# New orders of work for SyncE, TensorE, ScalarE and VectorE in a four-layer residual network on 8 cores

## The edit

The strings SP_ORDER, PE_ORDER, ACT_ORDER and DVE_ORDER are replaced by others that hold the same pieces, each once. Banks and slots of PSUM follow the new order of TensorE, as before. Apart from them nothing differs. The diff, cut to the heads of the four orders and to the places of the output projection of sample 1 (`bo.0@1`, `bo.1@1`, with `x3`) and of the mixes of sample 2 (`mix.1.0@2`, ...):

```diff
--- before.py
+++ after.py
...
-load.0@1 ahead.1@2 load.1@1 ahead.0@3 ahead.1@3 ahead.0@2 bcw.0@0 sx.0.2@0 bl.0@0 bcw.1@0 cl.0@0 bl.1@0 sx.1.3@0
-cl.1@0 spill@0 bcw.2@0 sx.2.1@0 sx.2.2@0 bl.2@0 load.1@2 sx.2.0@0 bl.3@0 sx.2.3@0 bl.4@0 cl.3@0 load.0@2 cl.2@0 bl.5@0
...
+load.0@1 ahead.0@3 ahead.1@3 ahead.0@2 load.1@1 ahead.1@2 spill@0 bcw.0@0 sx.0.2@0 cl.0@0 bl.0@0 bcw.1@0 sx.1.3@0
+cl.1@0 bl.1@0 bcw.2@0 sx.2.0@0 bl.3@0 sx.2.1@0 load.0@2 sx.2.2@0 sx.2.3@0 bl.2@0 bl.4@0 cl.2@0 bl.5@0 load.1@2 cl.3@0
...
-gm1.0.0@0 gm2.0.0@0 gm1.0.1@0 gm2.0.1@0 wc.0.0@0 wc.2.0@0 wc.1.0@0 wc.0.1@0 wc.1.1@0 wc.0.2@0 wc.1.2@0 wc.2.1@0
-wc.0.3@0 wc.1.3@0 wc.2.2@0 gm1.2.0@0 wc.2.3@0 gm1.0.1@1 gm2.2.0@0 wc.3.0@0 turn.1.0.0@0 turn.1.0.1@0 wc.3.1@0 wc.3.2@0
-turn.1.0.2@0 turn.1.0.3@0 wc.3.3@0 up.1.0.0@0 up.1.0.1@0 up.1.0.2@0 up.1.0.3@0 gm1.2.1@0 down.1.0.0@0 up.1.0.4@0
-gm2.2.1@0 down.1.0.1@0 up.1.0.5@0 gm1.4.0@2 down.1.0.2@0 up.1.0.6@0 up.1.0.7@0 down.1.0.3@0 turn.1.1.0@0 down.1.0.4@0
-turn.1.1.1@0 up.1.0.8@0 gm2.4.0@2 gm1.4.1@2 turn.1.1.2@0 down.1.0.5@0 gm1.5.0@3 gm1.5.1@3 down.1.0.6@0 gm1.0.0@1
-gm2.4.1@2 turn.1.1.3@0 down.1.0.7@0 up.1.1.0@0 gm2.5.1@3 down.1.0.8@0 gm2.5.0@3 up.1.1.1@0 up.1.1.2@0 up.1.1.3@0
-down.1.1.0@0 gm2.0.0@1 down.1.1.1@0 up.1.1.4@0 up.1.1.5@0 down.1.1.2@0 up.1.1.6@0 down.1.1.3@0 down.1.1.4@0 gm2.0.1@1
-down.1.1.5@0 up.1.1.7@0 up.1.1.8@0 down.1.1.6@0 gm1.3.0@0 down.1.1.7@0 down.1.1.8@0 gm2.3.0@0 comb@0 gm1.3.1@0
...
-turn.1.1.1@3 bo.0@1 turn.1.1.2@3 down.1.0.6@3 turn.1.1.3@3 up.1.0.8@3 down.1.0.7@3 yi.3@2 up.1.1.0@3 down.1.0.8@3
-up.1.1.1@3 up.1.1.2@3 bo.1@1 up.1.1.3@3 seed.1.1@3 down.1.1.0@3 gm1.3.0@3 up.1.1.4@3 cen.2@2 down.1.1.1@3 down.1.1.2@3
...
+gm1.0.0@0 gm1.0.1@0 gm2.0.0@0 gm2.0.1@0 wc.0.0@0 wc.2.0@0 wc.1.0@0 wc.0.1@0 wc.1.1@0 wc.0.2@0 wc.0.3@0 wc.2.1@0
+wc.1.2@0 wc.1.3@0 wc.2.2@0 gm1.0.1@1 gm1.2.0@0 wc.2.3@0 gm2.2.0@0 wc.3.0@0 wc.3.1@0 turn.1.0.0@0 turn.1.0.1@0 wc.3.2@0
+turn.1.0.2@0 turn.1.0.3@0 wc.3.3@0 up.1.0.0@0 up.1.0.1@0 up.1.0.2@0 up.1.0.3@0 gm1.2.1@0 gm1.4.0@2 down.1.0.0@0
+up.1.0.4@0 down.1.0.1@0 up.1.0.5@0 gm2.2.1@0 down.1.0.2@0 down.1.0.3@0 up.1.0.6@0 up.1.0.7@0 down.1.0.4@0 turn.1.1.0@0
+turn.1.1.1@0 up.1.0.8@0 gm2.4.0@2 gm1.4.1@2 turn.1.1.2@0 turn.1.1.3@0 down.1.0.5@0 gm1.5.1@3 gm1.5.0@3 down.1.0.6@0
+down.1.0.7@0 up.1.1.0@0 gm1.0.0@1 down.1.0.8@0 gm2.4.1@2 gm2.5.1@3 gm2.5.0@3 up.1.1.1@0 up.1.1.2@0 down.1.1.0@0
+up.1.1.3@0 down.1.1.1@0 gm2.0.0@1 gm1.3.0@0 down.1.1.2@0 up.1.1.4@0 down.1.1.3@0 up.1.1.5@0 up.1.1.6@0 down.1.1.4@0
+up.1.1.7@0 up.1.1.8@0 down.1.1.5@0 down.1.1.6@0 gm2.0.1@1 down.1.1.7@0 down.1.1.8@0 gm2.3.0@0 comb@0 gm1.3.1@0
...
+conv.3.4@3 up.1.0.1@3 v.3@2 conv.2.4@3 bo.0@1 up.1.0.2@3 conv.2.5@3 conv.3.5@3 up.1.0.3@3 seed.1.0@3 gm1.2.1@3
+down.1.0.0@3 down.1.0.1@3 up.1.0.4@3 up.1.0.5@3 down.1.0.2@3 red.6@2 down.1.0.3@3 gm2.2.1@3 red.7@2 up.1.0.6@3 bo.1@1
...
-gp.0.0@0 gq.0.0@0 gv.0.0@0 ga.0.0@0 gn.0.0@0 gp.0.1@0 gq.0.1@0 gv.0.1@0 dist.0@0 ga.0.1@0 gn.0.1@0 relu.0@0 dist.1@0
-relu.1@0 ax@0 gp.4.0@2 ws.0@0 gp.0.1@1 ws.1@0 gp.4.1@2 gp.5.0@3 gq.2.0@0 gv.2.0@0 ws.2@0 ga.2.0@0 gq.0.1@1 gn.2.0@0
-tc.1.0.0@0 tc.1.0.1@0 tc.1.0.2@0 tc.1.0.3@0 gp.0.0@1 ws.3@0 lk.1.0.0@0 lk.1.0.1@0 lk.1.0.2@0 lk.1.0.3@0 gq.2.1@0
-gv.2.1@0 lk.1.0.4@0 ga.2.1@0 gp.5.1@3 gq.4.0@2 lk.1.0.5@0 gn.2.1@0 lk.1.0.6@0 lk.1.0.7@0 tc.1.1.0@0 gv.4.0@2
...
-tc.1.1.3@3 lk.1.0.8@3 x3.0@1 lk.1.1.0@3 edge.1.0@3 lk.1.1.1@3 da.7.0@2 lk.1.1.2@3 lk.1.1.3@3 da.7.1@2 x3.1@1
...
+gp.0.0@0 gp.0.1@0 gq.0.0@0 gv.0.0@0 ga.0.0@0 gn.0.0@0 gq.0.1@0 gv.0.1@0 dist.0@0 ga.0.1@0 gn.0.1@0 relu.0@0 dist.1@0
+relu.1@0 ws.0@0 gp.4.1@2 gp.0.1@1 ws.1@0 gp.0.0@1 gq.0.1@1 gv.0.1@1 gq.2.0@0 gv.2.0@0 gp.4.0@2 ga.2.0@0 gn.2.0@0
+tc.1.0.0@0 ws.2@0 tc.1.0.1@0 tc.1.0.2@0 gp.5.0@3 tc.1.0.3@0 lk.1.0.0@0 ws.3@0 lk.1.0.1@0 lk.1.0.2@0 lk.1.0.3@0
+gq.2.1@0 gv.2.1@0 gq.4.0@2 gv.4.0@2 lk.1.0.4@0 lk.1.0.5@0 ga.2.1@0 gn.2.1@0 lk.1.0.6@0 gp.5.1@3 lk.1.0.7@0 tc.1.1.0@0
...
+da.6.0@2 x3.0@1 da.6.1@2 lk.1.0.5@3 ga.2.1@3 gn.2.1@3 lk.1.0.6@3 tc.1.1.0@3 lk.1.0.7@3 tc.1.1.1@3 da.7.0@2 lk.1.0.8@3
+tc.1.1.2@3 tc.1.1.3@3 da.7.1@2 lk.1.1.0@3 lk.1.1.1@3 lk.1.1.2@3 ev.2@2 edge.1.0@3 lk.1.1.3@3 da.8.0@2 x3.1@1
...
-wv.1@0 ww.0@0 wu.0@0 wa.0@0 wu.1@0 wa.1@0 ww.1@0 kron.0@0 wb.0@0 wb.1@0 wa.2@0 wb.2@0 kron.1@0 wa.3@0 wb.3@0
-cap.1.0.0@0 cap.1.0.1@0 kron.2@0 cap.1.0.2@0 cap.1.0.3@0 kron.3@0 cap.1.0.4@0 cap.1.0.5@0 cap.1.0.6@0 cap.1.0.7@0
-cap.1.0.8@0 mr.0.0@2 mr.1.0@2 fin.1.0.0@0 cap.1.1.0@0 fin.1.0.1@0 cap.1.1.1@0 ms.0@2 cap.1.1.2@0 mc.0@2 cap.1.1.3@0
...
+ww.0@0 wv.1@0 wu.0@0 wu.1@0 ww.1@0 wa.0@0 wb.0@0 wa.1@0 wb.1@0 wa.2@0 kron.0@0 wa.3@0 kron.1@0 wb.2@0 wb.3@0
+cap.1.0.0@0 cap.1.0.1@0 cap.1.0.2@0 cap.1.0.3@0 cap.1.0.4@0 cap.1.0.5@0 cap.1.0.6@0 cap.1.0.7@0 kron.2@0 cap.1.0.8@0
+mr.0.0@2 mr.1.0@2 fin.1.0.0@0 cap.1.1.0@0 ms.0@2 fin.1.0.1@0 mc.0@2 cap.1.1.1@0 cap.1.1.2@0 cap.1.1.3@0 kron.3@0
...
-sc.6.0@2 sp4.3@2 db.5@2 sc.6.1@2 sc.7.0@2 cap.1.0.0@3 mix.1.0@2 cap.1.0.1@3 cap.1.0.2@3 cap.1.0.3@3 hc.6@2 mix.1.1@2
-sc.7.1@2 cap.1.0.4@3 cap.1.0.5@3 hc.7@2 cap.1.0.6@3 cap.1.0.7@3 db.6@2 sc.8.0@2 db.7@2 cap.1.0.8@3 mix.1.2@2 sc.8.1@2
...
+hc.5@2 sc.6.0@2 sc.6.1@2 db.5@2 cap.1.0.0@3 sp4.3@2 hc.6@2 sc.7.0@2 cap.1.0.1@3 cap.1.0.2@3 sc.7.1@2 cap.1.0.3@3
+hc.7@2 db.6@2 cap.1.0.4@3 cap.1.0.5@3 sc.8.0@2 cap.1.0.6@3 cap.1.0.7@3 sc.8.1@2 cap.1.0.8@3 db.7@2 hc.8@2 cap.1.1.0@3
+mix.1.0@2 cap.1.1.1@3 both.1.0@3 sc.9.0@2 cap.1.1.2@3 mix.1.1@2 cap.1.1.3@3 db.8@2 cap.1.1.4@3 sc.9.1@2 cap.1.1.5@3
+cap.1.1.6@3 cap.1.1.7@3 mix.1.2@2 hc.9@2 cap.1.1.8@3 sc.10.0@2 both.1.1@3 sc.10.1@2 db.9@2 hc.10@2 sc.11.0@2 sp4.0@3
```

More of the change, by code:

```diff
@@ L141 @@
[L141 to L145, removed]
@@ new lines @@
+sx.2.1@1 sx.2.0@1 bl.4@1 cl.3@1 cl.4@1 bl.5@1 bl.6@1 cl.5@1 sx.3.0@1 sx.3.2@1 sx.3.3@1 sx.3.1@1 spill@2 bl.7@1 bl.8@1
+cl.6@1 cl.7@1 load.0@3 bl.9@1 bcw.0@2 bcw.1@2 bcw.2@2 cl.8@1 cl.9@1 cl.0@2 sx.0.2@2 bl.0@2 bl.1@2 load.1@3 sx.1.3@2
+sx.2.2@2 store.0@0 bl.3@2 cl.1@2 cl.2@2 sx.2.0@2 bl.2@2 sx.2.3@2 sx.2.1@2 bl.5@2 store.1@0 bl.4@2 cl.3@2 bl.6@2 cl.5@2
+cl.4@2 back@1 sx.3.1@2 sx.3.2@2 sx.3.0@2 sx.3.3@2 cl.6@2 bl.7@2 cl.7@2 bl.8@2 cl.8@2 cl.9@2 bl.9@2 bcw.0@3 sx.0.2@3
+bcw.1@3 bl.0@3 sx.1.3@3 cl.1@3 cl.0@3 bl.1@3 sx.2.3@3 bcw.2@3 sx.2.2@3 bl.2@3 sx.2.0@3 sx.2.1@3 bl.3@3 cl.2@3 bl.5@3
@@ L158 @@
[L158 to L187, removed]
@@ L193 @@
[L193 to L197, removed]
@@ L198 @@
-up.0.0.8@1 up.0.1.0@1 down.0.0.7@1 v.3@3 red.4@3 up.0.1.1@1 down.0.0.8@1 up.0.1.2@1 seed.0.1@1 up.0.1.3@1 up.0.1.4@1
-down.0.1.0@1 down.0.1.1@1 down.0.1.2@1 red.5@3 down.0.1.3@1 up.0.1.5@1 up.0.1.6@1 down.0.1.4@1 up.0.1.7@1 red.6@3
-up.0.1.8@1 down.0.1.5@1 down.0.1.6@1 down.0.1.7@1 down.0.1.8@1 red.7@3 cen.2@3 yi.3@3 var.2@3 bo.0@2 gm1.1.0@2 bo.1@2
-seed.0.0@2 gm1.1.1@2 gm2.1.0@2 red.8@3 turn.0.0.0@2 turn.0.0.1@2 turn.0.0.2@2 turn.0.0.3@2 up.0.0.0@2 up.0.0.1@2
-up.0.0.2@2 up.0.0.3@2 down.0.0.0@2 gm2.1.1@2 up.0.0.4@2 down.0.0.1@2 down.0.0.2@2 up.0.0.5@2 turn.0.1.0@2 down.0.0.3@2
@@ L203 @@
-up.0.0.6@2 down.0.0.4@2 up.0.0.7@2 turn.0.1.1@2 down.0.0.5@2 turn.0.1.2@2 red.9@3 up.0.0.8@2 turn.0.1.3@2 red.10@3
-down.0.0.6@2 up.0.1.0@2 up.0.1.1@2 down.0.0.7@2 down.0.0.8@2 up.0.1.2@2 up.0.1.3@2 up.0.1.4@2 up.0.1.5@2 seed.0.1@2
-down.0.1.0@2 down.0.1.1@2 up.0.1.6@2 red.11@3 cen.3@3 var.3@3 down.0.1.2@2 down.0.1.3@2 down.0.1.4@2 up.0.1.7@2 bo.0@3
-down.0.1.5@2 gm1.1.0@3 bo.1@3 gm2.1.0@3 down.0.1.6@2 gm1.1.1@3 up.0.1.8@2 down.0.1.7@2 turn.0.0.0@3 turn.0.0.1@3
-turn.0.0.2@3 turn.0.0.3@3 down.0.1.8@2 up.0.0.0@3 up.0.0.1@3 up.0.0.2@3 up.0.0.3@3 down.0.0.0@3 gm2.1.1@3 up.0.0.4@3
@@ L208 @@
-down.0.0.1@3 down.0.0.2@3 up.0.0.5@3 down.0.0.3@3 up.0.0.6@3 turn.0.1.0@3 down.0.0.4@3 turn.0.1.1@3 turn.0.1.2@3
-down.0.0.5@3 up.0.0.7@3 down.0.0.6@3 turn.0.1.3@3 down.0.0.7@3 up.0.0.8@3 up.0.1.0@3 up.0.1.1@3 down.0.0.8@3
-up.0.1.2@3 up.0.1.3@3 up.0.1.4@3 down.0.1.0@3 down.0.1.1@3 up.0.1.5@3 up.0.1.6@3 down.0.1.2@3 down.0.1.3@3 up.0.1.7@3
-down.0.1.4@3 down.0.1.5@3 up.0.1.8@3 down.0.1.6@3 down.0.1.7@3 down.0.1.8@3
+gm1.0.0@0 gm1.0.1@0 gm2.0.0@0 gm2.0.1@0 wc.0.0@0 wc.2.0@0 wc.1.0@0 wc.0.1@0 wc.1.1@0 wc.0.2@0 wc.0.3@0 wc.2.1@0
@@ new lines @@
+turn.1.0.0@1 conv.3.2@1 turn.1.0.1@1 turn.1.0.2@1 conv.2.3@1 cen.1@0 conv.2.4@1 turn.1.0.3@1 yi.2@0 conv.3.3@1 red.4@0
+conv.2.5@1 up.1.0.0@1 up.1.0.1@1 conv.3.4@1 conv.3.5@1 var.1@0 up.1.0.2@1 red.5@0 gm1.2.1@1 seed.1.0@1 v.3@0
+up.1.0.3@1 up.1.0.4@1 down.1.0.0@1 down.1.0.1@1 up.1.0.5@1 up.1.0.6@1 down.1.0.2@1 down.1.0.3@1 up.1.0.7@1 gm2.2.1@1
+down.1.0.4@1 up.1.0.8@1 down.1.0.5@1 turn.1.1.0@1 turn.1.1.1@1 turn.1.1.2@1 turn.1.1.3@1 down.1.0.6@1 up.1.1.0@1
+up.1.1.1@1 down.1.0.7@1 up.1.1.2@1 down.1.0.8@1 red.6@0 up.1.1.3@1 red.7@0 seed.1.1@1 up.1.1.4@1 down.1.1.0@1
@@ new lines @@
+gm1.3.0@1 down.1.1.1@1 up.1.1.5@1 up.1.1.6@1 down.1.1.2@1 up.1.1.7@1 down.1.1.3@1 up.1.1.8@1 down.1.1.4@1 cen.2@0
+down.1.1.5@1 down.1.1.6@1 var.2@0 down.1.1.7@1 down.1.1.8@1 gm2.3.0@1 yi.3@0 gm1.3.1@1 conv.0.0@2 red.8@0 conv.0.1@2
+gm2.3.1@1 conv.1.0@2 conv.1.1@2 f1@1 conv.0.2@2 red.9@0 f2@1 conv.1.2@2 conv.0.3@2 f3@1 bc.0@1 conv.1.3@2 bc.1@1
```

(37 more changed lines are left out.)

169 lines of the change are left out of this document (87 added, 82 removed).

## What the kernel has to compute

```python
x = x + _L0_conv_ref(_gn(x), ...)   # masked 3x3 convolution, 256 channels, 28 x 28
x = x + _L1_conv_ref(_gn(x), ...)   # filtered leaky ReLU (below)
x = x + _L2_conv_ref(_gn(x), ...)   # 3-level state-space block (below)
x = x + _L3_conv_ref(_gn(x), ...)   # filtered leaky ReLU
return x                            # (32, 256, 28, 28) f32

def _L0_conv_ref(x, weight, bias, mask_weight, filter, padding):
    ...
    x_relu = jnp.maximum(x * mask, 0.0)
    out = lax.conv_general_dilated(x_relu, weight, window_strides=(1, 1), padding=[(padding, padding), (padding, padding)], ...)
    return out + bias.reshape(1, -1, 1, 1)

# L1 and L3
y = _upfirdn2d_sep(x, up_filter, UP, 1, PADDING, float(UP * UP))
y = y + bias[None, :, None, None]
y = jnp.where(y >= 0, y, y * SLOPE) * GAIN
y = jnp.clip(y, -CLAMP, CLAMP)
y = _upfirdn2d_sep(y, down_filter, 1, DOWN, (0, 0, 0, 0), 1.0)

# L2: x, z = 1x1 convolution of the input; f1, f2, f3 = x at three scales; two directions at each scale
dA = jnp.exp(delta[..., None] * A)
dBx = delta[..., None] * Bs[:, :, None, :] * xt[..., None]
def step(h, inp):
    da, dbx, c = inp
    h = h * da + dbx
    return (h, jnp.einsum('bdn,bn->bd', h, c))
...
y = ys.transpose(1, 0, 2) + xt * Dv
return _layernorm(y, g, be)
...
out = out1 * jax.nn.silu(z)
return _conv1x1(out, out_w, out_b)
```

## Baseline

| | before |
|---|---|
| time, median of 3 runs | 824.82 us (824.3 to 834.81) |
| the profiled execution's own time | 820.67 us |
| its span, slowest core | 818.7 us |
| spans of the 8 cores | 810.6 to 818.7 us |
| granted TensorE clock, mean | 0.958 to 0.968 |
| TensorE busy | 734.6 us, 90% |
| VectorE busy | 711.4 us, 87% |
| ScalarE busy | 546.2 us, 67% |
| DMA queue 1, share of 16 engines | 29.9% |

### Its profile

How to read it: one execution, slowest core, us unless ns; L and a number is a source line. 1 busy time by engine, 2 the same in 40 slices (tenths; PEclk the granted TensorE clock), 3 DMA queues, 4 the chain that set the end, 5 groups by cost and what they waited for, 6 DMA issues and landing times.

```text
span 818.7 us, 11473 instructions; the slowest of 8 cores (810.6 to 818.7 us)
## 1 busy us (share of the span) xinstructions
PE 734.6 (90%) x4236; PEld 499.6 (61%) x4236; DVE 711.4 (87%) x668; ACT 546.2 (67%) x1135; POOL 1.8 (0%) x5
## 2 busy tenths in 40 slices
...
GB/s 222 225 1 1 0 2 155 211 99 60 197 92 27 159 122 146 40 98 218 22 49 180 197 60 80 222 74 40 11 81 235 60 14 197 164 42 38 1 20 40
...
## 3 DMA queue, kind: packets, MB, share of 16 engines
q1 hardware_dynamic: 30284, 79.11, 29.9%
...
## 4 chain that ended last, share of the span: by engine, by line
DVE 25%; PE 17%; issue 13%; ACT 9%; DMA 1%; DVEq 0%; ACTq 0%; SPq 0%
DVE hb L1799 10%; DVE hb L1820 5%; PE ps L1014 5%; DVE hb L1781 4%; PE ps L1050 4%; DVE ys L1663 2%; PE ps L1154 2%; PE ps L992 1%; ACT da L1471 1%; PE ps L1068 1%; ACT L1549 1%; DMA xb<-xs 1%; ACT da L1476 1%; ACT xp L1264 1%; PE ps L1170 1%
## 5 line engine op out<-in xcount | busy, mean ns | idle before, releaser
L1799 DVE TENSOR_TENSOR_SCAN hb<-da,hb 128x1570 f32<-128x1570 f32 (+2 forms) x88 | 286.8, 3275 | 1.8 <-ACT da L1471 1.0
L1050 PEld LDWEIGHTS ps<-down_k,ys 121*128 121x128 f32 x1152 | 143.4, 195 | 25.7 <-DVE ys L1663 13.5
L1050 PE MATMUL ps<-down_k,ys 121*128 121x66 f32 (+2 forms) x1152 | 147.4, 278 | 7.2 <-DVE ys L1663 7.2
L1014 PE MATMUL ps<-xt,up_k 123*121 123x256 f32 (+2 forms) x512 | 148.7, 425 | 3.9 <-ACT ys L1370 2.3
L950 PE MATMUL ps<-pad,conv_w 128*128 128x392 f32 x432 | 151.1, 495 | 0.0
L1820 DVE TENSOR_TENSOR hb<-hb,c_t 128x3136 f32<-128x3136 f32 (+1 forms) x47 | 140.8, 3000 | 0.2
L1370 ACT ACTIVATE ys<-ps 121x512 f32<-121x512 f32 x144 | 84.4, 594 | 80.4 <-PE ps L1014 62.5
L1476 ACT ACTIVATE da<-dx_t,a_neg 128x784 f32<-128x784 f32 x128 | 113.6, 943 | 5.1 <-DVE hb L1799 4.2
L950 PEld LDWEIGHTS ps<-pad,conv_w 128*128 128x128 f32 x432 | 79.9, 189 | 57.0 <-issue 3.8
L1781 DVE TENSOR_TENSOR hb<-dx_t,b_t 128x3136 f32<-128x3136 f32 x32 | 109.2, 3414 | 3.4 <-PE ps L1154 3.3
L1014 PEld LDWEIGHTS ps<-xt,up_k 123*121 123x121 f32 x512 | 80.8, 188 | 41.7 <-ACT ys L1370 16.0
...
...
## 6 DMA issues: line engine op xcount, KB each, us to landing
...
```

Of the source, the lines that this page charges most:

```text
L1014: mm = nc.tensor.matmul(out[0:KP, at:at + len(tiles) * P], up_k[1 - p][0:KP + 2, 4 * a + b, :], x16[0:KP + 2, pa[0]:pa[-1] + 1:2, pb[0]:pb ...
L1050: mm = nc.tensor.matmul(img(ps[:, reg, 0:17 * WW])[:, h + h0:h + h1, w + w0:w + w1], ys[0:KP, y % NY, at + n * P:at + (n + 1) * P], down_k ...
L1799: nc.vector.tensor_tensor_scan(h, a, b, 0.0, ALU.mult, ALU.add).then_inc(scan_done, 1)
```

## Measured

The edit saved 1.2% of the run time.

The kernel after takes 814.3 us, median, against 824.8 us before; the ratio is 0.9875, 95% interval 0.9846 to 0.9903, so 8 to 13 us faster and inside 2%. One further execution of each (889.15 us after, 859.91 us before) was in a slower state that either kernel can fall into, and is left out of these figures. The profiled execution after took 813.83 us, with a span of 811.8 us on the slowest core (818.7 before).

A forecast was written before the change was run, and what follows sets the result against it. VectorE, busy for 98.62 of 100 us from 300 to 400 us, was taken to bound more than 350 us of the span. Gains of 2, 4 and 2 us elsewhere gave 824.8 - 8 = 817 us, range 804 to 830 us.

The forecast's parts named there:

- the ceiling of a VectorE that is nearly always busy: VectorE busy for 98.62 of 100 us from 300 to 400 us; such stretches fill more than 350 us of the span.
- the one for the last part: From 600 to 700 us VectorE idles for 7.9 us; the new order gains half of that, 4 us.
- the one for the opening: Opening filter pass, 60 to 110 us, where TensorE is busy for 47.20 of 50 us at clock 0.84: 2 us gained.
- the third: Single waits elsewhere in the kernel: 2 us gained.
- TensorE's waits there small: From 540 to 700 us TensorE waits only 6.7 us for a VectorE product and 4.7 us for ScalarE's group norm squares.
- no order can win in the VectorE-bound stretches: Where waits pass through scans and products on VectorE, no order can win anything: more than 350 us of the span.
- the way to the other side: A 3.3 us scan or a wait left exposed in VectorE-bound stretches; two per sample over three samples cost 20 us: 837 us.

## Review

### Why the prediction was right, and where it was not

The prediction was 817 us, from the ceiling of a VectorE that is nearly always busy between the first and the last scan, with 2 us from the opening, 4 us from the 100 us in which VectorE still idled, and 2 us from single waits elsewhere. The kernel took 814.3 us against 824.8, ratio 0.9875 (0.9846 to 0.9903). The direction and the total were right. Of the three terms, the one for the last part was too small, the one for the opening has the size of what was timed but not for the reason given, and the third had the wrong sign.

**The main cause: the last sample's scans, where VectorE lost 6.7 us less.** From the end of sample 2's scans to the end of sample 3's VectorE idled for 8.9 us before and 2.2 us after (mean of the cores). With only the pieces that start after 575 us in the new order, the kernel took 814.5 us, ratio 0.9902, and ended 5.5 us earlier by the median core, against 5.9 us for the whole change. The prediction gave this place 4 us, half of the idle it saw from 600 to 700 us; the new order removed 6.7 us of 7.9 in that window. It read the place rightly and the share too low.

**What the waits were.** Over half of it is orders that held each other up. TensorE stood for 6.2 us before a reduction whose product VectorE had not made, with a ready upward matmul behind it, and VectorE then waited 1.8 us for the clip that hung on that matmul; two other reductions stood behind blocked downward matmuls and cost VectorE 0.8 and 1.2 us. Three reductions moved in TensorE's order of the old kernel shortened the scans of sample 3 by 2.9 us (155.9 to 153.0, median core), ratio 0.9931 (0.9904 to 0.9959); the whole new last part shortens them by 5.3 us. The prediction called TensorE's waits there small, 6.7 us and 4.7 us, and did not read them as the cause. The 6.2 us one was. One clip moved by itself gained nothing: its wait went from 1.9 us to none and the fifth clip's from 0.4 to 1.7 us. So the rest of the gain belongs to the other moves of the new last part, which starts this filter pass 12 us later and ends it 6 us earlier; which of them give it was not run.

Before, the ready upward matmul started at 696.64 us, right behind the reduction that had waited for 6.19 us: a piece that waits holds up all behind it on its engine. The Trainium skill, PSUM — Partial Sum Buffer, section "Engine vs sequencer instructions", says of ScalarE, VectorE and GpSimdE that their queues are strict FIFO and of TensorE that its matmuls start and complete in program order; the trace agrees with this order.

**The opening: a bigger head start, hardly any of it kept.** The prediction gave 2 us. The first scan came 4.3 us earlier (129.5 to 125.2), of which 3.6 us lie in the second half of the first filter pass (32.2 to 28.6 us between its first transpose and its last matmul). TensorE spent 10.2 us of that at half clock (granted clock 0.5) before and 3.4 us after, which at the same work is half of 6.8 us, 3.4, and it idled there for 0.6 and 1.3 us: this gain is the clock, and not a better order of the pieces. In the kernel before, two of the eight cores had no half clock there; they took 27.8 us for the same part in the old order and reached the first scan at 125.0 and 125.2 us, while no core with the new opening, in three kernels, had more than 3.4 us of half clock there. By stretch on core 2 (the third number from the end is the granted clock), before:

```profile
80.00:85.00 5.00, 5.00 (x20) 3.95 (x19) 0.43 (x2) 3.75 (x10) 0.00 (x0) 0.50 0.00 0
85.00:90.00 5.00, 5.00 (x10) 2.57 (x11) 2.20 (x6) 1.72 (x5) 0.00 (x0) 0.50 0.00 0
```

after:

```profile
80.00:85.00 5.00, 4.39 (x21) 3.07 (x21) 3.23 (x9) 4.26 (x15) 0.00 (x0) 0.83 0.00 0
85.00:90.00 5.00, 5.00 (x26) 3.22 (x24) 2.55 (x10) 3.53 (x8) 0.00 (x0) 0.83 0.00 2
```

With only the opening new, 4.3 us at the first scan became 2.7 us of timed gain (ratio 0.9967, 0.9946 to 0.9989), and nothing in its profiled execution (815.4 us against 815.1). The prediction gave no reason why a lead of the opening should last, and this step failed: a lead carries through a VectorE-bound stage only as long as no new wait comes with it, and stretches of half clock brought such waits (one at 385 to 389 us, on four cores before and on all eight with the opening new, goes with 1.7 us more between two samples' first scans). What the engine did that the clock fell where it did is not settled by these runs.

**The middle: the term with the wrong sign.** The prediction gave 2 us to single waits elsewhere and held that no order can win in the VectorE-bound stretches. No run contradicts the second for a stretch that is busy for 98.62 of 100 us, but an order can lose there: VectorE idled for 4.1 us before and 8.3 us after between the first scan of sample 0 and the last of sample 2. With only the pieces from 135 to 575 us in the new order the kernel was slower, ratio 1.0039 (1.0025 to 1.0053), 5.1 us by the median core, and VectorE waited 3.5 to 5.8 us there, by core, at six or seven clips for ScalarE, against 0 to 0.6 us. This is the way to the other side that the prediction named, a wait exposed where nothing absorbs it, at about 4 us in place of its 20.

**The sum.** By stage, in VectorE's idle time, mean of the cores: -3.1 (opening), +4.2 (middle), -6.7 (last sample), +0.6 (end) = -5.0 us, and 0.6 us less of busy time, which is the 5.6 us between the mean spans. Against 2 + 4 + 2 = 8 us the total was near because an underrated term and a term of the wrong sign cancelled, which is luck. The profiled executions show 6 us of the timed 10, so either figure can be set beside the 8. With both ends new and the middle old the kernel ended 7.3 us earlier by the median core; its timed ratio, 0.9879 (0.984 to 0.9917), can't be told from that of the full change.

**TensorE's clock did not make the main gain.** The mean granted clock is 0.958 to 0.968 before and 0.958 to 0.967 after, and in the scans of sample 3, where the time was won, TensorE was at half clock for 30.7 us before and 32.4 us after (median core).
